# A transformer layer with experts: another order of the prologue and of the first two groups

### What does this kernel compute?

```python
mod = (_silu(c) @ wmod).reshape(2, 6, 1, 256)          # sa, ca, ga, sb, cb, gb
ga, gb = floors of |.| at 0.25, sign kept
h = layernorm(x) * (1 + ca) + sa                       # x: (2, 2048, 256)
# attention block on h
n = layer_norm(h, ln1_w, ln1_b)
Q = elu(n @ q_w.T + q_b) + 1; K = elu(n @ k_w.T + k_b) + 1   # 64 features
V = n @ v_w.T + v_b
h2 = h + linear(causal_linear_attn(Q, K, V), o_w, o_b)
h2 = h2 + f2(gelu(f1(layer_norm(h2, ln2_w, ln2_b))))   # hidden 1024
x = x + ga * h2
# experts: 8, hidden 1024, top 2
h3 = layernorm(x) * (1 + cb) + sb
x = x + gb * moe(h3)
```

### What does the change do?

The five vectors `ln1_w, ln1_b, ln2_w, ln2_b, v_b` and the two biases `qk_b, f1_b` come as one tensor in one load; the loads of x for the first group move to ScalarE's queue, ahead of its first activation; the semaphores of the loads are split. ScalarE makes the copies of the modulation and the upper halves of the attention weights, VectorE only the lower ones, after the first group's moments. The `up` halves of the feed-forward are made after the first group's attention rows, the `down` ones later still. In iteration 0 VectorE's work on the second group (`stats_x`, `centre_x`, `h_of`, `stats_h`) moves behind the middle state or later, and the gates' floor `GA` to iteration 1. TensorE runs ten products of ones before the modulation (and eight more ahead of `t2(0)`), and the first up chunk of group 0 ahead of the transposes `t1(1)`.

```diff
@@ sync
-            for b in range(B):
-                sp.dma_start(xa[:, TT * b:TT * b + TT, :], group_of(x, b, 0)).then_inc(s["x_loaded"], 16)
-            for k, v in ((LN1W, ln1_w), (LN1B, ln1_b), (LN2W, ln2_w), (LN2B, ln2_b), (VB, v_b)):
-                sp.dma_start(vec[:, k], v).then_inc(s["ld_vec"], 16)
+            sp.dma_start(vec[:], vecs).then_inc(s["ld_vec"], 16)
...
@@ tensor
+            pe.wait_ge(s["ones_set"], 1)
+            keep_clock(AWAKE, AT[2])
             pe.wait_ge(s["ld_mod"], 16)
             pe.wait_ge(s["silu_rep"], KD * B)
+            mod_products(0)
...
             pe.wait_ge(s["ld_mod_rest"], 16)
-            mod_products(1, 0)
-            pe.wait_ge(s["wprep"], 4)
-            mod_products(1, 1)
+            pe.wait_ge(s["whead"], 2 * KD)
+            mod_products(1)
+            mod_products(2)
...
-                    ffn_up(i - 1, range(0, 1), first=not G)
+                    ffn_up(i - 1, range(0 if G else 1, 1))
...
                 if first:
-                    pe.wait_ge(s["mod_copied"], 2)
-                    mod_products(2, 0)
-                    mod_products(2, 1)
+                    keep_clock(AWAKE - 2, FF[0])
                 if A:
                     t2(i)
...
+                if first:
+                    pe.wait_ge(s["t2_hi"], KD)
+                    pe.wait_ge(s["t2_lo"], KD)
+                    pe.wait_ge(s["bias_ready"], 3)
+                    ffn_up(0, range(0, 1), first=True)
                 if NEXT:
                     t1(i + 1)
@@ scalar
+            for b in range(B):
+                act.dma_start(xa[:, TT * b:TT * b + TT, :], group_of(x, b, 0)).then_inc(s["x_loaded"], 16)
             act.wait_ge(s["ld_c"], 16)
...
+            attention_scales()
+            attention_heads()
+            mod_copies(1)
             norm_h(0)
-            mod_copies(1)
+            mod_copies(2)
             attention_rows(0)
+            up_heads()
             iteration(0, True, False, False, True, first=True)
@@ scalar, new
+            def attention_scales():
+                act.wait_ge(s["ones_set"], 1)
+                for b in range(B):
+                    act.wait_ge(s["mod_mm"], b + 1)
+                    act.activation(mod[:, b, SA, :], mod_bank[0][b][:, 0:D], ACT.Copy).then_inc(s["mod_ready"], 1)
+                    act.activation(mod[:, b, CA, :], mod_bank[0][b][:, D:2 * D], ACT.Identity, bias=ones[:, 0:1]) \
+                        .then_inc(s["mod_ready"], 1)
+
+            def attention_heads():
+                act.wait_ge(s["ld_vec"], 16)
+                act.wait_ge(s["ld_qk"], 16)
+                for k in range(KD):
+                    act.activation(wqk_hi[:, k, :], wqk_raw[:, k, :], ACT.Identity,
+                                   scale=vec[:, LN1W.start + k:LN1W.start + k + 1]).then_inc(s["whead"], 1)
+                act.wait_ge(s["wvo_mm"], 1)
+                act.activation(wvo_raw, FF[1][:].rearrange("p (k n) -> p k n", k=KD), ACT.Copy) \
+                    .then_inc(s["wvo_raw_ready"], 1)
+                for k in range(KD):
+                    act.activation(wvo_hi[:, k, :], FF[1][:, D * k:D * k + D], ACT.Identity,
+                                   scale=vec[:, LN1W.start + k:LN1W.start + k + 1]).then_inc(s["whead"], 1)
@@ vector, prologue
             modulate(xa, CA, SA, "h_ready")
-            for k in range(KD):
-                step(V.tensor_scalar(elu[:, P * k:P * k + P], wqk_raw[:, k, :], ...
-            V.tensor_copy(wqk_hi[:], ewqk).then_inc(s["wprep"], 1)
...
-            V.tensor_tensor(wvo_lo[:], h2[:, 0:2, :], wvo_hi[:].bitcast(F32), ALU.subtract).then_inc(s["wprep"], 1)
             stats_h(0)
+            for k in range(KD):
+                dve.wait_ge(s["whead"], k + 1)
+                V.scalar_tensor_tensor(wqk_lo[:, k, :], wqk_raw[:, k, :], vec[:, LN1W.start + k:LN1W.start + k + 1],
+                                       wqk_hi[:, k, :].bitcast(F32), ALU.mult, ALU.subtract).then_inc(s["wprep"], 1)
...
@@ vector, iteration
                     rest(xt1_hi, xt1_lo, TP, "t1_hi", "t1_lo", i)
+                if F and A and not G:
+                    down_rests(range(4))
...
                 if first:
-                    stats_x(1)
-                    centre_x(1)
+                    up_rests()
...
                 if first:
-                    dve.wait_ge(s["mod_copied"], 2)
-                    floor_gate(GA, gb_bc[:], "mod_ready")
-                    h_of(1)
-                    stats_h(1)
-                elif NEXT:
+                    middle_state(i)
+                if NEXT:
                     stats_x(i + 1)
...
-                if A:
+                if A and not first:
                     middle_state(i)
...
                 if G:
                     gate_weights(i - 2)
-                if NEXT and not first:
+                if first:
+                    centre_x(i + 1)
+                if NEXT:
                     h_of(i + 1)
                     stats_h(i + 1)
```

More of the change, by code:

```diff
@@ L35, with adaln_moe_program @@
 EARLY = 2
-def adaln_moe_program(nc, x, c, wmod, wqk, qk_b, ln1_w, ln1_b, v_w, v_b, o_w, o_b, ln2_w, ln2_b,
-                      f1, f1_b, f2, f2_b, gate, w1, b1, w2, b2, out):
+AWAKE = 10
+def adaln_moe_program(nc, x, c, wmod, wqk, vecs, v_w, o_w, o_b, f1, f2, f2_b, gate, w1, b1, w2, b2, out):
     B, N, D = x.shape
@@ L239, in S @@
             return s[name]
-        for name in """ld_c ld_mod ld_mod_rest ld_vec ld_attn ld_ffn ld_first ld_rows consts mod_w mod_c silu_e silu_rep mod_mm mod_copied mod_ready
-                prep_vec wvo_mm wvo_raw_ready wprep ffn_bias ffn_bias_mm bias_ready first_hi pool_step dve_step
+        for name in """ld_c ld_mod ld_mod_rest ld_vec ld_qk ld_vo ld_ob ld_up ld_ffn ld_first consts ones_set silu_e silu_rep mod_mm mod_copied mod_ready
+                prep_vec qkb_mm wvo_mm wvo_raw_ready whead wprep ffn_head ffn_bias_mm bias_ready ffn_down_ready first_hi pool_step dve_step
                 x_loaded xr_loaded x2_stored scattered b2_first
@@ L466, in _, with mod_products, keep_clock @@
                 pe.sem_inc(s[name], per_tile)
+            def mod_products(n):
+                for b in range(B):
+                    for k in range(KD):
+                        last = pe.matmul(mod_bank[n][b][:], rep[:, B * k + b, :],
+                                         wmod_raw[:, k, 512 * n:512 * n + 512], start=(k == 0), stop=(k == KD - 1))
+                    last.then_inc(s["mod_mm"], 1)
+            def keep_clock(products, bank_):
+                for _ in range(products):
+                    pe.matmul(bank_[:, 0:P], ones[:], ones[:], start=True, stop=True)
+            pe.wait_ge(s["ones_set"], 1)
+            keep_clock(AWAKE, AT[2])
             pe.wait_ge(s["ld_mod"], 16)
             pe.wait_ge(s["silu_rep"], KD * B)
-            def mod_products(n, b):
-                for k in range(KD):
[L473 to L480, removed]
+            mod_products(0)
+            pe.wait_ge(s["ld_vo"], 16 * 2)
             for k in range(KD):
@@ L485, in _ @@
             last.then_inc(s["wvo_mm"], 1)
-            pe.wait_ge(s["ld_vec"], 16 * 5)
+            pe.wait_ge(s["ld_vec"], 16)
+            pe.wait_ge(s["ld_qk"], 16)
             for k in range(KD):
@@ L523, in t1 @@
                 if first:
-                    pe.wait_ge(s["mod_ready"], 2)
+                    pe.wait_ge(s["mod_ready"], 2 * B)
                 else:
@@ L706, in iteration @@
                     carry(i, 1)
+                if F and not G:
+                    pe.wait_ge(s["ffn_down_ready"], 4)
                 if F:
@@ L882, in norm_2 @@
                 normed(NORM_2, a, h2, xn2)
[L884 to L888, removed]
             def mod_copies(n):
@@ L893, in mod_copies, with up_heads @@
                     act.wait_ge(s["mod_mm"], 2 * n + b + 1)
-                    act.activation(mod[:, b, 2 * n:2 * n + 2, :].rearrange("p j d -> p (j d)"), mod_bank[2 * n + b][:],
+                    act.activation(mod[:, b, 2 * n:2 * n + 2, :].rearrange("p j d -> p (j d)"), mod_bank[n][b][:],
                                    ACT.Copy).then_inc(s["mod_copied"], 1)
+            def attention_scales():
+                act.wait_ge(s["ones_set"], 1)
+                for b in range(B):
+                    act.wait_ge(s["mod_mm"], b + 1)
[14 more added lines that the diff above has]
+                                   scale=vec[:, LN1W.start + k:LN1W.start + k + 1]).then_inc(s["whead"], 1)
+            def up_heads():
+                act.wait_ge(s["ld_up"], 16)
+                for k in range(KD):
+                    act.activation(up_hi[FFN][:, k, :], raw_up[:, k, :], ACT.Identity,
+                                   scale=vec[:, LN2W.start + k:LN2W.start + k + 1]).then_inc(s["ffn_head"], 1)
             def down_heads():
+                act.wait_ge(s["ld_ffn"], 16 * 4)
                 for n in range(2):
```

(88 more changed lines are left out.)

62 lines of the change are left out of this document (22 added, 40 removed).

### What does the profiler show before the change?

How to read it: one execution, slowest core, us unless ns; L and a number is a source line. 1 busy time by engine, 2 the same in 40 slices (tenths; PEclk the granted TensorE clock), 3 DMA queues, 4 the chain that set the end, 5 groups by cost and what they waited for, 6 DMA issues and landing times.

```text
span 835.4 us, 18479 instructions
## 1 busy us (share of the span) xinstructions
PE 762.1 (91%) x5532; PEld 697.1 (83%) x5533; DVE 592.1 (71%) x1705; ACT 428.1 (51%) x873; POOL 331.3 (40%) x318
## 2 busy tenths in 40 slices
PE   4869999999999998998889999899999999999973
PEld 2637878787888877798889998899999999999963
DVE  6666898889898978787567656575568655657662
ACT  0436455655647464643445545456465565464640
POOL 1331426363736463546423433343335233214243
PEclk9778999999999999999999999999999999999997
DMA  8600021221303050227533422443326233225342
GB/s 271 197 23 27 1 83 48 80 70 57 126 1 128 0 179 8 84 72 250 111 77 77 108 43 35 138 128 51 54 38 222 38 51 51 46 37 143 46 120 64
DMA packets 53072, 70.61 MB, mean 85 GB/s; under 512 B 7600, under 2 KB 45360, under 8 KB 53040
## 3 DMA queue, kind: packets, MB, share of 16 engines
q0 software_dynamic: 18336, 35.93, 18.7%
q1 hardware_dynamic: 34704, 34.30, 13.4%
HBM read 44.91 MB, written 26.34 MB: 85 GB/s over the span
## 4 chain that ended last, share of the span: by engine, by line
PE 54%; issue 13%; DVE 12%; POOL 9%; DMA 5%; ACT 3%; DVEq 1%; SPq 0%; ACTq 0%; POOLq 0%
PE ff L459 5%; PE ff L461 4%; PE ff L460 4%; POOL slots L1785 4%; PE at L785 4%; PE at L786 4%; PE at L787 4%; PE yp L785 4%; PE yp L787 4%; PE yp L786 4%; PE at L459 3%; PE at L460 3%; PE at L461 3%; DMA slots<-h,pos_u 3%; POOL rstd L1753 2%
## 5 line engine op out<-in xcount | busy, mean ns | idle before, releaser
L1856 POOL DMA_INDIRECT out<-xn,tok_u x70 | 121.7, 1738 | 237.0 <-DVE xn L1551 224.9
L1530 DVE TENSOR_TENSOR act_lo<-r_ring,act_hi 128x256 fp32r<-128x256 f32 (+1 forms) x256 | 113.5, 461 | 79.4 <-ACT act_hi L1018 74.1
L459 PE MATMUL ff<-xt_hi,up_hi 128*128 128x256 f32 (+3 forms) x444 | 147.3, 332 | 9.9 <-issue 4.8
L461 PE MATMUL ff<-xt_hi,up_lo 128*128 128x256 f32 (+3 forms) x444 | 141.5, 319 | 0.0
L460 PE MATMUL ff<-xt_lo,up_hi 128*128 128x256 f32 (+3 forms) x444 | 141.4, 318 | 0.0
L1017 ACT ACTIVATE r_ring<-ff,b_cur 128x256 f32<-128x256 f32 (+1 forms) x128 | 67.8, 529 | 132.3 <-PE ff L461 131.7
L459 PEld LDWEIGHTS ff<-xt_hi,up_hi 128*128 128x128 f32 x444 | 83.7, 188 | 25.5 <-issue 11.1
L461 PEld LDWEIGHTS ff<-xt_hi,up_lo 128*128 128x128 f32 x444 | 83.6, 188 | 5.5
L460 PEld LDWEIGHTS ff<-xt_lo,up_hi 128*128 128x128 f32 x444 | 83.9, 189 | 3.2
L785 PE MATMUL at<-down_hi,act_hi 128*128 128x256 f32 x304 | 86.0, 283 | 0.0
L786 PE MATMUL at<-down_lo,act_hi 128*128 128x256 f32 x304 | 85.8, 282 | 0.0
(11 more groups left out here) (306 smaller groups left out, 2158.5 us busy)
## 6 DMA issues: line engine op xcount, KB each, us to landing
hob<-slots SPq DMA_DIRECT2D x72, 132.0 KB
raw_down<-in_w POOLq DMA_DIRECT2D x9, 1024.0 KB, 6.7
raw_up<-in_w POOLq DMA_DIRECT2D x9, 1024.0 KB, 7.6
xa<-in_x SPq DMA_DIRECT2D x18, 256.0 KB, 4.3
out<-x SPq DMA_DIRECT2D x16, 256.0 KB, 2.5
xr<-in_x SPq DMA_DIRECT2D x12, 256.0 KB, 3.9
slots<-pad_rows SPq DMA_DIRECT2D x11, 264.0 KB, 4.7
out<-xn,tok_u POOLq DMA_INDIRECT x70, 3.9
```

What stands on the lines that cost most here:

```text
L459: pe.matmul(dst, lh, rh, start=(k == 0), stop=False)
L461: last = pe.matmul(dst, ll, rh, start=False, stop=(k == chunks - 1))
L1530: V.tensor_tensor(r_lo[:, m, 0:P * width], r_ring[:, m, 0:P * width], r_hi[:, m, 0:P * width].bitcast(F32), ALU.subtract).then_inc(s["r_sp ...
L1856: G_.indirect_dma_start(out.rearrange("b n d -> (b n) d"), bass.IndirectOffsetOnAxis(ap=tok_u[:, t:t + 1], axis=0), y[:, t, :], None, boun ...
```

### What were the times without the change?

| | |
|---|---|
| time, median of 3 runs | 837.36 us (836.9 to 838.78) |
| the profiled execution's own time | 837.0 us |
| its span | 835.4 us |
| TensorE (PE) busy | 762.1 us, 91% of the span |
| VectorE (DVE) busy | 592.1 us, 71% |
| ScalarE (ACT) busy | 428.1 us, 51% |
| GpSimd (POOL) busy | 331.3 us, 40% |
| the chain that ended last, by engine | PE 54%, issue 13%, DVE 12%, POOL 9%, DMA 5%, ACT 3% |

### Did it help?

New time over old: 0.9886, so faster.

| | kernel before | changed kernel |
|---|---|---|
| time, median of 4 runs each | 838.06 us (836.9 to 838.78) | 829.25 us (826.43 to 831.32) |
| ratio, 95% interval | | 0.9886 [0.9859, 0.9913] |
| span of the profiled execution | 835.4 us | 827.5 us |

What follows compares the result with a forecast made beforehand. The prediction took the first 60 us as bound by one chain through the engines, not TensorE's throughput. Its terms, -8.0 - 5.7 + 2.3 + 0.7 = -10.7 us, gave 826.7 us, range 822.5 to 831.5.

Steps and rivals of the forecast that it cites:

- The prologue's term: Before the first iteration: weights' 3.8 us out from between, x first and ScalarE's modulation copies 4.2 us; together -8.0 us.
- the loads and the copies: In the prologue: x first, no longer behind vectors, and ScalarE's copies of the modulation, estimated to gain another 4.2 us.
- one chain: First 60 us: one chain through the engines bounds the kernel; an order that shortens it starts everything behind it earlier.
- ScalarE's longer list: Prologue: weight halves, then copies ahead of the rows in ScalarE's queue, may eat a little of the -8.0 us.
- The term of iteration 0: Between score masks (end 44.1 us) and attend (50.4), only the 0.4 us middle state is left: -5.7 us.
- What comes back: Losses after the reordering of the first two groups: +2.3 us and +0.7 us.
- the late second group: Second group's h follows the first group's second norm; its transposes come later, the up chunk not covering their eviction: +2.3 us.
- the gate and the `down` lower halves: Iteration 1: this work lies mostly in idle time of VectorE, costing +0.7 us.
- GpSimd's sum: GpSimd's 2.34 us sum for the second group's h stands ahead of that group's norm; part of the +2.3 us term.
- the gain reaches the end: Behind the early part, groups and experts do the same work as before, so the -10.7 us should reach the end.

### Why was the prediction right, and where it was not?

The time was forecast at 826.7 us, 822.5 to 831.5, and measured at 829.25 us against 838.06. The main cause of the gain is the prologue. A kernel with the new prologue, its ten products of ones included, and the old order of the first two groups took 827.74 us, a ratio of 0.9866 [0.9822, 0.9910], against 0.9886 [0.9859, 0.9913] for the whole change; its first query product stood at 24.23 us, the change's at 24.21, that of the kernel before at 32.74. And in the prologue the part without which nothing is left is that ScalarE makes the upper halves of the attention weights: with them back on VectorE, behind the first group's moments, and all else of the change in place, the ratio was 1.0021 [0.9984, 1.0058]. That same work on VectorE ahead of the moments was not tried.

The prologue's term came out near in size and was explained by half. It was put at -8.0 us; the first query product came 8.5 us earlier. By the rows, the first norm came 8.3 us earlier: 3.8 for the weights that no longer stand ahead of the moments, 2.3 for the new loads, 1.4 for ScalarE's copies of the modulation together with the products of ones, and 0.8 in GpSimd's steps between moments and norm, where its power took 1.13 us instead of 2.07. For the loads and the copies the forecast had 4.2 us, where these rows give 3.7.

The forecast took it as one chain, VectorE's rows, from which 3.8 us of weights are taken and before which x no longer waits. But when the moments alone were moved ahead of the weights, the first norm came 2.0 us earlier and the first query product only 0.16 us, and the time stayed (838.1 us, 0.9984). There is a second chain of nearly the same length: the product of value and output weights, its copy and halves, TensorE's modulation products that wait for them, and then the transposes in TensorE's list. In the kernel before, the modulation products ended at 27.00 us and the rows at 29.48. With the moments ahead of the weights on the same engine the rows were there at 27.44, but the products ended later, and the transposes began at 29.72. So shortening the rows in this way makes the second chain longer and hands the end to it; the new loads alone gave 2.6 us at the first query product and a ratio of 0.9979 [0.9955, 1.0002]. The change shortened both, so they meet: the rows are there at 21.20 us and TensorE is free at 21.28.

ScalarE's longer list was named as something that may eat a little. At the first norm it ate nothing, as ScalarE waited 0.66 us for GpSimd there; and it is the reason that the weights left VectorE's list. With the halves back on VectorE, behind the rows, that engine copied the product of the weights only at 16.92 us, where ScalarE's copy begins at 12.27 us in the changed kernel. The Trainium skill, page "Perfetto Trace Analysis", section "Optimizing Scalar/DVE Operations", says that moving work from VectorE to ScalarE may make sense where VectorE is saturated. The trace agrees for the stretch that mattered, not for the span: with the halves on it VectorE was busy for 8.99 of the 10 us from 10 to 20 us, but for 71% of the span, and idle for 6.00 us ahead of 28.49.

The term of iteration 0 was put at -5.7 us (its own rows give 5.9: 50.39 less 44.13, less 0.4). At group 0's second norm the change was 4.7 us ahead of the kernel with the new prologue and the old order (46.62 against 51.36). The forecast took the row at 50.39 us as the beginning of attend. It is its second half; the first had run from 44.11 to 47.50 us, hidden behind VectorE, and now stands open (35.21 to 38.78 us). A shorter way from the second half to the norm gave part of that back, 7.9 us instead of 9.6; GpSimd's four steps in it took 2.36 us instead of 3.10, and in the old order VectorE's `down` lower halves had run beside them.

What comes back was the step that failed in size. It was put at 2.3 us for the late second group and 0.7 for the gate and the `down` lower halves. The second group's query product was only 0.8 us ahead of the kernel with the old order (57.97 against 58.81), so 3.9 us were lost up to there. GpSimd's sum, which the forecast named, holds the second group's norm back by about 0.5 us of this: VectorE had that group's moments at 49.63 us, and the sum ended at 50.15. VectorE's own work on the group, its h and moments from 44.22 to 49.63 us, stands ahead of the norm too, now behind the first group's moments; how the rest of the 3.9 us divides was not tried. After that another 3.3 us went, as group 1's norm stood 2.4 us behind the kernel with the old order (87.65 against 85.24). The `down` halves did lie in idle time: VectorE waited 0.86 us behind them. The gate's floor did not: its 2.37 us stand in iteration 1, from 66.77 to 69.14 us, with no idle time around them. With this floor alone moved into VectorE's wait of iteration 0 the way from group 0's norm to group 1's was 3.3 us shorter, and the time was 825.43 us, a ratio of 0.9844 [0.9793, 0.9896], whose interval overlaps the change's. So the new order of the two groups, forecast as a gain of 2.7 us net, was a loss of 2.4 at that row, read from one execution of each; at the end of the kernel the two are not told apart.

One gain was not in the forecast. Without the products of ones TensorE's first eight modulation products took 6.71 us instead of 4.45 and the first query product stood at 26.13 us instead of 24.21, so 1.9 of the prologue's 8.5 us hang on them. Group 1's norm came 2.6 us later and the ratio was 0.9917 instead of 0.9886, with intervals that overlap; the granted clock differed in both directions between the two executions (1.00 without against 0.83 with from 20 to 30 us, 0.50 against 0.72 from 50 to 60), so the 2.6 us are not a clean price of the ones. That the time fell near the forecast is partly luck: a gain that was not seen made up for part of what came back, 7.2 us instead of 3.0.

That the gain reaches the end was right: from group 1's second norm to the end the span holds 739.1 to 741.1 us in seven of the eight kernels here, and 744.1 in the kernel before with only the new loads. The 6.7 us of lead at that row and the 8.8 of the medians differ by about as much as those rests do; the interval begins at 7.3 us. No cause is claimed for the difference.

### What carries over to other kernels?

Before counting what leaves one engine's list, follow the second longest way to the same instruction: here rows and weights met at the first transposes, and only the edit that shortened both moved the end. Work moved "into idle time" must be laid against that engine's own timeline in the stretch where it lands; 2.4 us of gate lay in a wait in iteration 0 and in an unbroken run of work in iteration 1. And a row that all later work hangs on, here the second norm of group 1, shows where variants part, though one execution's clock moves such a row too: by 1.5 us at group 0's norm here, between two kernels that differ in 2.37 us of VectorE's work which lay in a wait ahead of it.

### What did the runs show of the hardware that was not expected?

TensorE's pace moved single terms of the sum by a microsecond or two. In the changed kernel the same eight transposes took 1.06 us at 21.30 us, behind continuous products (granted clock 1.00 from 21.0 to 22.5 us), and 1.97 us at 48.75, behind 6.33 us of waiting (0.50 from 48.75 to 50.75). The first eight modulation products took 3.63 to 4.45 us in the four kernels that run products of ones ahead of them and 5.48 to 6.71 in the four that do not, although the granted clock reads 1.00 from 0 to 10 us in all eight; so here the row of the clock did not show the slower pace.

GpSimd and VectorE held each other up. From the timeline of the kernel before with only the new loads, 0 to 36 us:

```profile
22.42 2.48 DVE L1243 SCALAR_TENSOR_TENSOR up_lo<-raw_up,vec,up_hi 128x1024 fp32r<-128x1024 f32 x2
22.53 2.07 POOL L1752 TENSOR_TENSOR rstd<-rstd,neg_half 128x4 f32<-128x4 f32 x1
```

and from that of the changed kernel with the upper halves back on VectorE, 0 to 36 us:

```profile
19.93 2.35 POOL L1786 TENSOR_TENSOR hob<-xa,ob_bc 128x1024 f32<-128x1024 f32 x1 [0.17 <-PE yp L499]
...
20.67 1.63 DVE L1252 COPY next_slot<-slot_base 128x8 f32<-128x8 f32 x1
```

The power of 4 columns took 2.07 us beside VectorE's two instructions of 1.24 each, and 1.04 in the norm of x of the same kernel; 22.42 + 1.24 + 1.04 = 24.70, near its end at 24.60, as if it had waited for the first of the two. VectorE's copy of 8 columns took 1.63 us, and 0.18 in the changed kernel; it ended at 22.30, GpSimd's sum at 22.28. The Trainium skill, page "SBUF — State Buffer", section "Who interferes with whom", says that a VectorE instruction with two SBUF inputs contends with a GpSimd instruction that reads SBUF. The first pair of rows agrees with it. For VectorE's 2-port modes, which a copy can enter, the same section of the Trainium skill says that whoever issues first gets the ports that the two engines share for the whole instruction, and that the other blocks. The second pair, a copy with one input behind a sum, agrees with that in order and times; that the copy ran in such a mode no row shows.
